# Second norm's factors made in the joining stage, and finer waits in the mixes

## What was changed

The first norm's factors move to rows 0 to 2 of `norm_rows`, the second norm's to rows 3 to 7. S1, S2, the squares and the ring `rows` are allocated ahead of the mix; `rows` is set to zero at the start of the mix, and its first three rows are loaded at the mix's end. The arithmetic on the second norm's factors moves into the join. It is made in two parts: columns 0 to 383 (pixel rows 0 to 127), with three norms among its steps, and columns 384 to 1151, whose last nine steps go one behind each of the first nine pairs of rows, and whose store goes behind the first six tiles. In both mixes TensorE waits for six pieces of a chunk before its first third, for the seventh before the second and for the eighth before the last.

```diff
--- before.py
+++ after.py
...
-        loaded = p.mix1_loaded if early else [p.sem(f"{name}_parts_loaded{k}") for k in range(2)]
+
+        loaded = p.mix1_loaded if early else chunk_sems(p, name)
...
-                    sp.dma_start(dst, src[chunk, :, :, at, :].rearrange("t p b n -> p t (b n)")).then_inc(loaded[k], 16)
+                    sp.dma_start(dst, src[chunk, :, :, at, :].rearrange("t p b n -> p t (b n)")
+                                 ).then_inc(loaded[k][max(piece - 5, 0)], 16)
...
                 if sums:
+                    for k in range(len(p.join_rows)):
+                        sp.wait_ge(p.join_rows_zeroed, k + 1)
+                        load_join_first(sp, p, k)
                     for k in range(OR):
                         sp.wait_ge(stored[k], 16 * (C // OR + 1))
                     for k in range(len(p.join_ab)):
                         load_join_ab(sp, p, k, k)
-                    sp.wait_ge(halves_ready, 1)
-                    for row, (q, half) in enumerate(((0, 0), (0, 1), (1, 0), (1, 1), (1, 0))):
-                        sp.dma_start(p.norm_rows[row].rearrange("(t p) k -> p t k", p=128),
-                                     halves[:, q, half, :].rearrange("p (t k) -> p t k", t=KT)).then_inc(rows_stored, 16)
-                    sp.wait_ge(rows_stored, 16 * 5)
...
-                        if c == 0:
-                            pe.wait_ge(loaded[k], (i + 1) * (16 * 8))
                         pe.wait_ge(evacuated, i * BODY + n + 1)
                         for t in range(KT):
                             dst = bank[n % 2][t][:, 0:N]
+                            if c == 0:
+                                pe.wait_ge(loaded[k][t], (i + 1) * (16 * (6, 1, 1)[t]))
                             for kt in range(KT):
...
-                    act.wait_ge(var_ready, 1)
-                    act.activation(sq[0][:, :], sq[1][:, :], ACT.Sqrt).then_inc(root_ready, 1)
...
-                    dve.memset(S1[:, :], 0.0).then_inc(tail, 1)
-                    dve.wait_ge(tail, 1)
+                    for k in range(len(p.join_rows)):
+                        dve.memset(p.join_rows[k][:, :, :], 0.0).then_inc(p.join_rows_zeroed, 1)
+                    dve.memset(S1[:, :], 0.0).then_inc(s1_zeroed, 1)
+                    dve.wait_ge(s1_zeroed, 1)
...
-                    dve.wait_ge(s2_added, C + 2)
-                    step(dve.tensor_scalar(S1[:, :], S1[:, :], 1.0 / C, None, ALU.mult))
-                    step(dve.tensor_tensor(S1[:, :], S1[:, :], S1[:, :], ALU.mult))
-                    step(dve.scalar_tensor_tensor(out=sq[1][:, :], in0=S2[:, :], scalar=1.0 / C, in1=S1[:, :],
-                                                  op0=ALU.mult, op1=ALU.subtract))
-                    dve.tensor_scalar(sq[1][:, :], sq[1][:, :], 0.0, EPS, ALU.max, ALU.add).then_inc(var_ready, 1)
-                    dve.wait_ge(root_ready, 1)
-                    step(dve.reciprocal(S2[:, :], sq[0][:, :]))
-                    refined_rsqrt(dve, step, S2[:, :], sq[1][:, :], S1[:, :])
-                    step(dve.tensor_tensor(S1[:, :], S2[:, :], sq[1][:, :], ALU.mult))
-                    for q, whole in enumerate((S2, S1)):
-                        step(dve.tensor_copy(halves[:, q, 0, :], whole[:, :]))
-                        step(dve.tensor_tensor(halves[:, q, 1, :], whole[:, :], halves[:, q, 0, :], ALU.subtract))
-                    dve.sem_inc(halves_ready, 1)
...
+def load_join_first(engine, p, t):
+
+    rows = p.join_rows[t].shape[1]
+    engine.dma_start(p.join_rows[t][0:3, :, :], p.norm_rows[0:3, t * rows:(t + 1) * rows, :]).then_inc(p.join_loaded[t], 16)
...
+                src_of = lambda q, half, part: halves[:, q, half, PARTS[part]].rearrange("p (t k) -> p t k", k=N)
+                rows_of_part = (slice(0, 128), slice(128, N))
+
+                def store_second(part):
+                    sp.wait_ge(halves_ready, part + 1)
+                    for row, (q, half) in enumerate(((0, 0), (0, 1), (1, 0), (1, 1), (1, 0))):
+                        sp.dma_start(p.norm_rows[3 + row, rows_of_part[part], :].rearrange("(t p) k -> p t k", p=128),
+                                     src_of(q, half, part)).then_inc(rows_stored, 16)
+                    sp.wait_ge(rows_stored, (part + 1) * 16 * 5)
+                store_second(0)
                 for k in range(RING):
-                    sp.wait_ge(rows_zeroed, k + 1)
-                    load_rows(k, k)
+                    sp.dma_start(rows[k][3:8, :, :], p.norm_rows[3:8, k * ROWS:(k + 1) * ROWS, :]
+                                 ).then_inc(second_loaded[k], 16)
 
                 def body(i, more):
                     for k in range(RING):
...
-                with sp.Fori(0, BODIES - 1) as i:
+                body(0, True)
+                store_second(1)
...
+                    upto = 3 if isinstance(i, int) and i == 0 else 128
                     for r in range(2):
-                        last = pe.matmul(psr[:, r, 0:N], lhsT=p.s_rows[:, :], rhs=rows[k][:, 2 * u + r, :],
+                        last = pe.matmul(psr[:, r, 0:N], lhsT=p.s_rows[0:upto, :], rhs=rows[k][0:upto, 2 * u + r, :],
...
+                    if u == 0 and isinstance(i, int) and i == 0:
+                        pe.wait_ge(second_loaded[k], 16)
...
                 gate_argument(0, 0, 0)
-                spread_second(0, 0, 0)
                 spread_first(0, AHEAD // PAIRS, AHEAD % PAIRS)
                 gate_argument(0, 0, 1)
+                spread_second(0, 0, 0)
...
+                for part, at in enumerate(PARTS):
+                    act.wait_ge(var_ready, part + 1)
+                    act.activation(sq[0][:, at], sq[1][:, at], ACT.Sqrt).then_inc(root_ready, 1)
...
-                for k in range(RING):
-                    dve.memset(rows[k][:, :, :], 0.0).then_inc(rows_zeroed, 1)
...
+                def factor_step(part, j):
+
+                    var, root, r, other = (t[:, PARTS[part]] for t in (sq[1], sq[0], S2, S1))
+                    half = lambda q, h: halves[:, q, h, PARTS[part]]
...
+                    if j == 0:
+                        last = dve.tensor_scalar(other, other, 1.0 / C, None, ALU.mult)
...
+                    elif j == 4:
+                        dve.wait_ge(root_ready, part + 1)
+                        last = dve.reciprocal(r, root)
...
+                    last.then_inc(r2_step[part], 1)
+
+                def factors_done(part):
+                    dve.wait_ge(r2_step[part], 14)
+                    dve.sem_inc(halves_ready, 1)
+
                 def step(i, k, t):
                     for u in range(PAIRS):
+                        n = k * PAIRS + u
                         scale_gate(i, k, u)
                         if exists(t, (u + AHEAD) // PAIRS):
                             norm(*pair_ahead(i, k, u, AHEAD))
                         times_gate(i, k, u)
-                for n in range(AHEAD):
+                        if isinstance(i, int) and i == 0 and n < 9:
+                            factor_step(1, 5 + n)
+                            if n == 8:
+                                factors_done(1)
+                for j in range(4):
+                    factor_step(0, j)
+                dve.wait_ge(r2_step[0], 4)
+                dve.sem_inc(var_ready, 1)
+                norm(0, 0, 0)
+                for j in range(4):
+                    factor_step(1, j)
+                dve.wait_ge(r2_step[1], 4)
+                dve.sem_inc(var_ready, 1)
+                norm(0, 0, 1)
+                factor_step(0, 4)
+                norm(0, 1, 0)
+                for j in range(5, 14):
+                    factor_step(0, j)
+                factors_done(0)
+
+                norm(0, 1, 1)
+                factor_step(1, 4)
+                for n in range(4, AHEAD):
                     norm(0, n // PAIRS, n % PAIRS)
                 over_tiles(dve, step)
...
+def chunk_sems(p, name):
+    return [[p.sem(f"{name}_parts_loaded{k}_{part}") for part in range(3)] for k in range(2)]
...
```

More of the change, by code:

```diff
@@ L262, in _ @@
                 for row, half in enumerate((0, 1, 0)):
-                    sp.dma_start(p.norm_rows[5 + row].rearrange("(t p) k -> p t k", p=128),
+                    sp.dma_start(p.norm_rows[row].rearrange("(t p) k -> p t k", p=128),
                                  halves[:, half, :].rearrange("p (t k) -> p t k", t=KT)).then_inc(rows_stored, 16)
@@ L472, in _ @@
                 step(dve.memset(s3[:, :], 0.0))
-                for row in (5, 6):
+                for row in (0, 1):
                     step(dve.tensor_copy(s3[:, row:row + 1], p.st0[:, 0:1]))
-                step(dve.tensor_tensor(s3[:, 7:8], p.st0[:, 0:1], s3[:, 5:6], ALU.subtract))
+                step(dve.tensor_tensor(s3[:, 2:3], p.st0[:, 0:1], s3[:, 0:1], ALU.subtract))
                 dve.sem_inc(col_ready, 1)
@@ L512, in load_factor_rows @@
 def load_factor_rows(engine, p, row, k):
```

(72 more changed lines are left out.)

## What the kernel has to compute

```python
# layer 0, xn = LayerNorm(GroupNorm(x)) * ln1_g + ln1_b
a1, a2, b1, b2 = split(xn @ W_proj, 4)
g  = sigmoid(xn @ W_gate)
a, b = sigmoid(a1) * a2, sigmoid(b1) * b2
ab = einsum('bikc,bjkc->bijc', a, b)
x  = x + g * (LayerNorm(ab, ln2_g, ln2_b) @ W_ab)      # eps 1e-5, over the channels c
# layer 1, v = GroupNorm(x)
left, right = v @ Wa.T + ba, v @ Wb.T + bb
x  = x + einsum('bikd,bkjd->bijd', left, right)
```

## Baseline

| what | us |
|---|---|
| median of three runs | 4178.87 |
| the profiled execution, its own time | 4183.97 |
| its span | 4182.2 |
| TensorE busy | 3614.3 (86%) |
| VectorE busy | 2845.2 (68%) |
| ScalarE busy | 2507.4 (60%) |
| GpSimd busy | 2205.5 (53%) |

### One profiled run, no edit

How to read it: one execution, slowest core, us unless ns; L and a number is a source line. 1 busy time by engine, 2 the same in 40 slices (tenths; PEclk the granted TensorE clock), 3 DMA queues, 4 the chain that set the end, 5 groups by cost and what they waited for, 6 DMA issues and landing times. The chain is left out here.

```text
span 4182.2 us, 81877 instructions
## 1 busy us (share of the span) xinstructions
PE 3614.3 (86%) x29573; PEld 2933.8 (70%) x29573; DVE 2845.2 (68%) x4298; ACT 2507.4 (60%) x3697; POOL 2205.5 (53%) x1177
## 2 busy tenths in 40 slices
PE   7997999999999799999599999768777768877887
PEld 4556888888888588888355555467777756666666
DVE  6776777777776466666788888689999952222222
ACT  7985777777776455555466666577777742222222
POOL 1115666666665355555588888677997920000000
PEclk9998999999999899999799999889999989988999
DMA  7866999999997999999699999589999999999998
GB/s 269 288 233 217 312 292 310 293 308 295 306 297 217 352 374 383 387 380 340 222 354 356 357 358 358 200 262 333 341 336 310 344 339 403 406 405 407 404 402 329
DMA packets 968764, 1367.89 MB, mean 327 GB/s; under 512 B 26235, under 2 KB 818229, under 8 KB 965173
## 3 DMA queue, kind: packets, MB, share of 16 engines
q1 hardware_dynamic: 968628, 1366.02, 92.9%
HBM read 834.48 MB, written 531.44 MB: 327 GB/s over the span
## 5 line engine op out<-in xcount | busy, mean ns | idle before, releaser
L643 PE MATMUL zset<-const_rows,rt 128*128 128x256 f16 x2304 | 629.1, 273 | 32.6 <-DMA rt<-norm_rows 32.6
L1455 PE MATMUL sqbank<-kap,half_ones 128*128 128x128 f16 x2304 | 513.7, 223 | 164.9 <-DVE sq_stage L1530 125.7
L645 PE MATMUL zset<-wh,pj_yh 128*128 128x256 f16 x2304 | 629.1, 273 | 0.0
L647 PE MATMUL zset<-wh,pj_yl 128*128 128x256 f16 x2304 | 629.0, 273 | 0.0
L646 PE MATMUL zset<-wl,pj_yh 128*128 128x256 f16 x2304 | 629.0, 273 | 0.0
L694 DVE SCALAR_TENSOR_TENSOR zset<-zset,pj_sig 128x512 f32<-128x512 f32 x576 | 401.6, 699 | 278.9 <-ACT pj_sig L669 278.9
L917 DVE SCALAR_TENSOR_TENSOR mix_o<-mix_bank,mix_res 128x384 f32<-128x384 f32 x384 | 206.7, 555 | 563.8 <-PE mix_bank L823 402.6
L902 ACT ACTIVATE mix_res<-mix_res,mix_st 128x1152 f32<-128x1152 f32 x128 | 173.0, 1351 | 555.3 <-DMA mix_res<-x 555.3
L622 POOL TENSOR_TENSOR pj_yl<-x_rows,pj_yh 128x512 f16<-128x512 f32 x288 | 332.8, 1156 | 316.5 <-ACT pj_yh L657 316.5
L851 POOL TENSOR_TENSOR mix_S<-mix_S,mix_sq 128x1152 f32<-128x1152 f32 x128 | 340.2, 2658 | 282.6 <-ACT mix_sq L838 282.6
L669 ACT ACTIVATE pj_sig<-zset 128x512 f32<-128x512 f32 x576 | 342.7, 597 | 219.4 <-PE zset L647 180.5
(11 more groups left out here) (251 smaller groups left out, 11172.4 us busy)
## 6 DMA issues: line engine op xcount, KB each, us to landing
x_rows<-in_x SPq DMA_DIRECT2D x24, 3072.0 KB, 14.6
r_rows<-r_full SPq DMA_DIRECT2D x96, 768.0 KB, 13.9
a_parts<-pj_stage_a SPq DMA_DIRECT2D x72, 1024.0 KB, 5.2
b_parts<-pj_stage_b SPq DMA_DIRECT2D x72, 1024.0 KB, 9.1
mix_pb<-b_parts SPq DMA_DIRECT2D x64, 1152.0 KB, 10.3
ab_sum<-mix_o SPq DMA_DIRECT2D x128, 576.0 KB, 8.0
mix_pa<-a_parts SPq DMA_DIRECT2D x64, 1152.0 KB, 12.8
parts_first<-in_x SPq DMA_DIRECT2D x96, 768.0 KB
```

Of the source, the lines that this page charges most:

```text
L643: pe.matmul(dst, lhsT=rt[k][:, t0 // QT, kt * 128:(kt + 1) * 128], rhs=p.const_rows[:, u, w], start=True, stop=False)
L645: pe.matmul(dst, lhsT=hi, rhs=p.wh[:, w], start=False, stop=False)
L647: last = pe.matmul(dst, lhsT=lo, rhs=p.wh[:, w], start=False, stop=True)
L1455: pe.matmul(dst, lhsT=p.half_ones[:, :], rhs=p.kap1[:, int(r), :], start=True, stop=False)
```

## Measured

Faster: a run takes 0.7% less time than it did.

The changed kernel took 4149.23 us, the median of four runs (4142.52 to 4154.25), the kernel before 4177.76 us (four runs, 4168.6 to 4184.23). The ratio is 0.993, 95% interval 0.9907 to 0.9952: faster by 28.5 us. The profiled execution of the changed kernel has a span of 4151.2 us, 31.0 less than before.

A forecast was written before the change was run, and what follows sets the result against it. It took serial factor work between first mix and join, TensorE's waits for pieces in the first mix, and DMA in the second as limits; 8 + 3 + 5 + 3 = 19 us gave 4159 us, 8 times in 10 within 4141 to 4177.

The forecast's parts named there:

- The moved factors, net 8 us: Between first mix and join: first gate scaling 12 to 13 us earlier, about 5 us given back in the join, net 8.
- The early part: Start of the join: it can begin near 1992.5 instead of 2015.9 us, first gate scaling at 2020 to 2021 us.
- What is given back: In the join: nine second-part factor steps, about 7 us, and the store's hold of the DMA queue, together 5 us.
- holds the DMA queue once: In the join: the store behind six tiles holds the DMA queue once, counted within the 5 us given back.
- The strongest way to the other side: In the join: store waits behind loads, buffers and ring run dry, small transfers slow it; without mix gains, 4190 us.
- The first mix's start, 3 us: First chunk of the first mix: TensorE starts while the last two pieces land, about 3 us won.
- perhaps 5 of the 16.5 us: First mix, later chunks: finer waits save perhaps 5 of the 16.5 us that TensorE waits for pieces.
- The second mix, 3 us at its last chunk and nothing inside: Second mix: nothing inside, as DMA bounds it; about 3 us at its last chunk, where TensorE sets the end.

## Afterwards

### Why the prediction was right in its sum and off in its terms

The prediction was 4159 us, within 4141 to 4177, as a sum of 8 us net from the moved factors, 3 at the first mix's start, 5 inside the first mix and 3 in the second. Measured were 4149.23 us. The main cause of the outcome is the finer waits: put alone into the kernel before they brought it to 4149.45 us from 4178.11 (ratio 0.9927), all of what the whole change brings (28.5 us).

- **The moved factors, net 8 us.** The early part held: the join's first gate scaling was forecast 12 to 13 us earlier, and it came 11.9 us earlier behind the mix's last sum. What is given back was put at 5 us and is 9.3. The nine factor steps between the pairs of rows cost little (3.6 us of lead at their end, 2.0 some tiles later). The store of the second part's factors behind the join's sixth tile, "holds the DMA queue once", was mis-sized: the lead fell by 8.2 us within one tile, and when the store was put six tiles later the fall came six tiles later, 9.0 us of it. TensorE waited 6.0 us there for rows whose load stood behind the store. What is left is 2.6 us in the changed kernel's trace, and 0.4 to 1.9 in three variants with the store's wait in place. The store's own wait is only 2 us of the fall: with the store issued at the same place and waited for six tiles later, the fall was still 6.2 us. The strongest way to the other side named in the prediction was this store; it ate nearly all that the moved factors won, but did not make them a loss.
- **The first mix's start, 3 us.** Measured 6.0, of which 5.9 are still there at the first chunk's end. TensorE can do the first two thirds of the first channel, 18 products, ahead of the last piece. At 0.16 us a product, their pace at the granted clock 1.00, that is 2.9 us, about the forecast. But TensorE had been idle for 33 to 39 us, and its first products run at the granted clock 0.50 (1388 to 1392 us before, 1381 to 1385 us after), 0.32 us apart, and 18 of these are 5.8 us. Before, that slow stretch lay behind the last piece; after, it lies under the last two pieces' landing. The clock was not in the sum.
- **Inside the first mix, "perhaps 5 of the 16.5 us".** Measured 14.7, and 19.2 in the kernel with the waits alone; the three other traces with finer waits there lie between. Two things were mis-sized or left out. TensorE's idle times behind the mix's first wait fell from 20.6 to 11.3 us, since waits for VectorE at two chunks (4.1 us) went as well as more than 5 us of those for DMA. And the clock: before, six waits of 2.0 to 2.5 us stood ahead of chunks, and behind three of them the granted clock was 0.50, the lower level of 1.2 GHz; after, no wait is over 1.15 us and the clock stays at 1.00 from 1386 us to the mix's end. From 1400 to 1900 us TensorE did 2918 products in 481.5 us busy, 165.0 ns each, and after the change 3001 in 490.3, 163.4 ns each; 1.66 ns for each of 3001 is 5.0 us. The 9.3 us of idle time and these 5.0, an estimate, make up 14.3 of the 14.7.
- **The second mix, 3 us at its last chunk and nothing inside.** Measured 6.3 in that pair of traces; the stage takes 741.0 to 742.3 us in the three traces with coarse waits there and 736.0 to 737.6 in the four with fine ones, so 3 to 6 us. The place was wrong: by the issues of the mix's stores the lead over the kernel before grows from 25.2 to 28.0 us within the first chunk and to 29.0 by the next, and then by 2 over the other fourteen; at the last chunk it does not jump. That it is bound by DMA held: 406 GB/s where it was 405.

So the sum was 19 us for 28.5 measured, inside the range because a term that was too large (the factors, 8 for 2.6) stood beside three that were too small (11 for 27.0 together). That the one error made up for part of the others is luck.

On the clock, "TensorE: Matmul & The Clock Gate" of the Trainium skill (HAM oscillation — how this bites in real kernels) describes a kernel in which the wait for the next slice of data brings TensorE back to 1.2 GHz at every tile. The trace here agrees in kind: 0.50 behind 2.50 us of idle time, 1.00 behind 0.95; but of six waits of 2.0 to 2.5 us only three brought the clock down.

On the store, the fall of 6.2 us that stays when nothing waits for it is in this case's trace. "DMA: Bandwidth & Descriptors" of the Trainium skill (Queues, rings and completion order) says that each DMA engine takes the descriptors of a ring in their order, so a load issued behind a store also stands behind it; the traces fit that, but no run here puts the store on another ring.

What stays open: how the 6.2 us divide between the store's traffic and the slow clock behind TensorE's wait, and why the factors alone were faster by 6.9 us in the median while their stages show 1. The two parts measured alone, 28.7 and 6.9 us, add up to more than the whole change's 28.5; their intervals, 19 to 42 and 2 to 12 us, leave room for that.

### What to carry to other kernels

Let an engine wait for the part of a load that its first instructions read, above all where the waits bring TensorE's clock down: here the finer waits at the chunks of both mixes were worth 27 us, a third of the gain inside the first mix coming from the clock. Work moved off a serial stretch into a pipelined one is paid again where it meets the pipeline's tightest resource; here that was less VectorE's arithmetic than 0.98 MB stored through DMA engines that were already 0.93 busy. Follow the lead over the kernel before tile by tile: it shows at which tile a gain is lost, and moving the suspect by six tiles shows whether it is the suspect.

### What the runs showed of the hardware

The granted clock can fall behind waits of 2.0 to 2.5 us in the middle of a stage that looks steady, and does not fall behind each of them (three of six in the first mix of the kernel before): the window from 1400 to 1900 us shows 0.99 before against 1.00 after, which hides stretches of 0.50 behind three chunk boundaries.

The second mix moved 405 to 406 GB/s for 570 us. The Trainium skill's "DMA: Bandwidth & Descriptors" (Specifications) puts the HBM limit of a core at about 358 GB/s, half of what a stack gives its two cores, and the fabric's ceiling at 435. This kernel runs on one core, and its rate lies above the first figure and below the second; where figure and rate differ, the measurement decides.
